# Attention layers of a spectral-convolution kernel: value weights formed later on GpSimd, the last power ahead of two additions, and VectorE sharing the last pair of units

## The chip, the cores and the metric

The kernel runs on the 8 cores of one Trainium2 chip, four cores to a die. All cores run the same program on their own share of the data: a core holds the 32 images of one batch and makes 4 x 2 of the output images of the last layer. The metric is the device time of the slowest core in microseconds (us). A core has five engines with queues of their own, which meet only through semaphores: TensorE (PE, matrix products into PSUM banks), VectorE (DVE), ScalarE (ACT), GpSimd (POOL) and SyncE (SP, which here issues every DMA). The trace also gives the clock that TensorE was granted in a stretch, as a share of full speed: 1.00 is 2.4 GHz, 0.50 is 1.2 GHz.

## What is computed

Four layers follow one another, each `x = x + layer(groupnorm(x))`. The change lies in the first two, which are attention layers on Fourier modes. Cut to what matters:

```python
xn = inorm(groupnorm(x))                       # per image
k, q = spectral_conv(xn, wK), spectral_conv(xn, wQ)
v = spectral_conv(xn, wV)
attn = softmax(q @ k.T / sqrt(d))              # 32 heads, 32 x 32 images
out = attn @ v
projd = spectral_conv(out, wP)
attention = inorm(projd + x)
m = gelu(inorm(spectral_conv(inorm(attention), wM0)) + skip)
m = inorm(spectral_conv(m, wM1) + skip)
output = inorm(m) + attention
```

Layer 2 is an upsampled leaky ReLU between two filters, layer 3 one more spectral convolution.

## The kernel before

Everything is written out by hand: one Python function for each engine, in which the order of the lines is the order of that engine's queue, and every dependence is a semaphore. All images of a batch lie in SBUF, 128 columns for each; the loop over `L` runs over the two attention layers.

**Start of a layer.** `group_norm` on VectorE takes statistics of the 32 channel groups (line 390), exchanges them through TensorE and ScalarE (`whole_round`), and normalises four quarters of the images with two instructions each (lines 411 and 412). Each quarter counts up `xn_ready`. Then VectorE takes statistics of the 32 images (line 420), TensorE transforms the quarters (949) and the columns (`columns_out`, 959), and VectorE scales the mode columns into `X2` (1362) and makes the doubled copies for the skip term (1374, 1375), which counts up `t_ready`.

**Weights, on GpSimd.** Meanwhile GpSimd forms the weights of the query-key product (`a_form`, 32 x 64 up to 128 x 288 elements) and then the value weights: eight instructions of 128 x 576 elements (607 and 680), which end in `b_form`. The value weights are then cut into three bf16 parts: ScalarE copies the high part (801), GpSimd subtracts it (686), ScalarE copies the middle part (803), GpSimd subtracts (688), ScalarE copies the low part (805). SP moves each part with four DMAs (529).

**Scores.** For each of `KJ = 9` steps j three products z of 128 x 1024 elements are needed. VectorE makes two of them (1385, one operand in PSUM); the third is VectorE's for j below `ZOWN = 2` and GpSimd's from there on (695). TensorE multiplies the three in 24 matmuls (1007). Before step 0 and after it stand the matmuls of the skip term (`skip_scores`, 991), and between steps 0 to 3 those of `xb` (975), whose four results ScalarE copies (808) and SP stores (532). The softmax follows on VectorE (1392 to 1405) with the exponential on ScalarE (810), whose table is loaded just ahead of it. Then come eight products for the skip path (TensorE 1027, VectorE 1419) and the long loop over `kp`, in which TensorE repeats the value weights (1049), VectorE multiplies (1436), GpSimd adds (705) and TensorE sums (1082). That loop needs the three parts of the value weights moved.

**End of a layer.** The last 32 images are handled as eight units of four, in four pairs q. For a pair GpSimd takes an inverse root (a power, 717), VectorE makes factors from it (`second_factors`, 375 to 1537), ScalarE applies them, eight images for a pair (880), and GpSimd adds each unit to `x` (742). VectorE adds unit 7 itself (1639). The next `group_norm` waits for `x_done`.

The waits on GpSimd's queue around the cutting of the value weights are these:

```python
gp.wait_ge(S["hi_ready"], L + 1)
nc.gpsimd.tensor_tensor(f, f, part(0), sub).then_inc(S["r1_ready"], 1)
gp.wait_ge(S["mid_ready"], L + 1)
nc.gpsimd.tensor_tensor(f, f, part(1), sub).then_inc(S["r2_ready"], 1)
```

## Time and profile before

| | |
|---|---|
| median of 3 runs | 976.83 us (976.51 to 977.42) |
| profiled execution: its own time, its span | 978.54 us, 976.8 us |
| spans of cores 0 to 7 | 976.4, 966.8, 968.6, 976.1, 976.8, 968.7, 966.3, 971.3 us |
| busy on the slowest core (4): PE, DVE, ACT, POOL | 758.4, 559.3, 262.6, 368.9 us |
| chain that ended last, by engine | PE 62%, DVE 21%, ACT 5%, POOL 4%, DMA 3% |
| mean granted TensorE clock, core 4 | 0.867 |

The own time is 1.7 us above the span: what lies around the first and the last instruction. The median of the runs is 1.7 us below the own time of the profiled execution. The chain that ended last says which engine the end waited for, step by step; the busy shares are averages over stages that have different limits.

### The profile page before, as it was taken

How to read it: one execution, taken by the hardware profiler on the slowest of the kernel's cores; microseconds unless marked ns; L12 is line 12 of the kernel's file. 1: busy time of each engine (PE TensorE's matmuls, PEld its weight loads, DVE VectorE, ACT ScalarE, POOL GpSimd, SP SyncE). 2: the span in 40 equal slices, each digit the busy share in tenths (PEclk: the TensorE clock that was granted, in tenths of full speed). 3: DMA queues.
4: the chain of work that ended last, by engine and by line, in shares of the span. 5: the costliest groups of instructions: out<-in, count | busy, mean ns of one | idle time of the engine just before them, and what ended most of it. 6: DMA issues, size and time to landing. Idle time of an engine off the chain costs nothing.

```text
span 976.8 us, 20647 instructions; the slowest of 8 cores (966.3 to 976.8 us)
## 1 busy us (share of the span) xinstructions
PE 758.4 (78%) x8412; PEld 542.7 (56%) x8412; DVE 559.3 (57%) x1552; ACT 262.6 (27%) x637; POOL 368.9 (38%) x502
## 2 busy tenths in 40 slices
PE   0676999999972488799999984059999995678666
PEld 0652766698872464756688874023444443468554
DVE  3897488667695878488847786721212113333341
ACT  0221022235755231012224755102111110432000
POOL 6774188636455945078816546200000004010000
PEclk9889799999965688799989985579999998789787
DMA  7752011110000283011100000286673100409961
GB/s 208 151 90 65 1 50 47 49 46 2 2 0 1 65 123 73 22 34 50 31 1 3 2 1 1 58 219 127 127 118 80 50 1 2 87 1 176 174 110 28
DMA packets 84619, 60.46 MB, mean 62 GB/s; under 512 B 49128, under 2 KB 69772, under 8 KB 84396
## 3 DMA queue, kind: packets, MB, share of 16 engines
q1 hardware_dynamic: 84525, 59.14, 28.2%
q8 instruction: 67, 1.10, 0.5%
q14 instruction: 27, 0.22, 0.1%
HBM read 47.30 MB, written 8.86 MB: 58 GB/s over the span
## 4 chain that ended last, share of the span: by engine, by line
PE 62%; DVE 21%; ACT 5%; issue 4%; POOL 4%; DMA 3%; SPq 1%; DVEq 0%; POOLq 0%; ACTq 0%
PE bank L1194 8%; PE bank L1082 5%; PE bank L1212 5%; PE bank L1049 5%; PE bank L1271 3%; PE bank L1289 3%; PE bank L1027 3%; PE bank L1061 3%; PE bank L1151 3%; DVE columns L1385 3%; PE bank L1199 2%; PE bank L1258 2%; PE bank L1110 2%; DVE low_columns L390 2%; ACT columns L880 2%
## 5 line engine op out<-in xcount | busy, mean ns | idle before, releaser
L705 POOL TENSOR_TENSOR columns<-columns 128x128 f32<-128x128 f32 (+1 forms) x272 | 121.1, 447 | 76.9 <-DVE columns L1436 74.9
L1436 DVE TENSOR_TENSOR columns<-bank,columns 128x384 f32<-128x384 f32 (+1 forms) x272 | 126.5, 538 | 17.1 <-PE bank L1049 17.0
L1647 DVE SCALAR_TENSOR_TENSOR columns<-bank,columns 128x512 f32<-128x512 f32 x40 | 26.1, 689 | 129.1 <-ACT columns L894 129.1
L607 POOL TENSOR_TENSOR columns<-columns 128x132 f32<-128x132 f32 (+4 forms) x70 | 56.7, 809 | 96.7 <-DVE columns L1486 86.4
L1194 PE MATMUL bank<-x_rows,up_mats 120*128 120x512 f32 x160 | 76.1, 618 | 20.3 <-DMA x_rows<-scratch_x 20.3
L762 POOL MEMSET columns<- 128x12544 f32 x1 | 10.6, 10551 | 190.8 <-DVE low_columns L1652 190.8
L334 PE MATMUL bank<-low_columns 128*128 128x8 f32 (+2 forms) x72 | 15.1, 330 | 70.3 <-DVE low_columns L390 57.5
L1049 PE MATMUL bank<-columns,low_columns 96*128 96x384 bf16 (+1 forms) x272 | 63.9, 332 | 6.3 <-DVE columns L1436 2.0
L717 POOL TENSOR_TENSOR low_columns<-low_columns 128x8 f32<-128x8 f32 (+1 forms) x32 | 64.0, 2003 | 9.2 <-DVE low_columns L363 7.3
L1194 PEld LDWEIGHTS bank<-x_rows,up_mats 120*128 120x128 f32 x160 | 29.3, 193 | 61.6 <-issue 61.6
L1082 PE MATMUL bank<-columns 128*32 128x128 f32 (+1 forms) x1632 | 59.1, 279 | 0.5 <-POOL columns L705 0.5
L865 ACT ACTIVATE columns<-bank,low_columns 128x128 f32<-128x128 f32 x128 | 48.1, 456 | 24.6 <-PE bank L1164 16.7
L334 PEld LDWEIGHTS bank<-low_columns 128*128 128x128 f32 x72 | 13.5, 263 | 72.4 <-DVE low_columns L390 39.0
L1385 DVE TENSOR_TENSOR columns<-columns,bank 128x1024 f32<-128x1024 f32 x40 | 45.9, 1213 | 8.9 <-PE bank L1007 8.9
L1212 PE MATMUL bank<-columns 128*32 128x512 f32 x448 | 49.9, 594 | 0.0
L894 ACT ACTIVATE columns<-bank 128x512 f32<-128x512 f32 x40 | 22.1, 598 | 98.5 <-PE bank L1199 98.5
L1082 PEld LDWEIGHTS bank<-columns 128*32 128x32 f32 x1632 | 40.9, 112 | 13.5 <-ACT columns L830 9.3
L1049 PEld LDWEIGHTS bank<-columns,low_columns 96*128 96x128 bf16 x272 | 21.7, 99 | 41.1 <-DVE columns L1436 35.4
L1164 PE MATMUL bank<-low_columns,columns 66*128 66x128 f32 x256 | 42.8, 320 | 0.0
L1151 PE MATMUL bank<-low_columns,columns 128*128 128x128 f32 x256 | 36.9, 287 | 5.8 <-ACT columns L871 5.7
L420 DVE BATCH_NORM_STATS2 low_columns<-columns 128x6 f32<-128x128 f32 x192 | 40.5, 281 | 1.2
L830 ACT ACTIVATE columns<-bank 128x128 f32<-128x128 f32 (+1 forms) x102 | 20.6, 274 | 70.2 <-PE bank L1082 70.0
(212 smaller groups left out, 1548.5 us busy)
## 6 DMA issues: line engine op xcount, KB each, us to landing
x_rows<-scratch_x SPq DMA_DIRECT2D x24, 418.8 KB
columns<-in_w3r SPq DMA_DIRECT2D x12, 520.0 KB, 10.9
columns<-in_w3i SPq DMA_DIRECT2D x12, 520.0 KB, 12.5
columns<-scratch_xb SPq DMA_DIRECT2D x32, 192.0 KB
scratch_xn<-columns SPq DMA_DIRECT2D x8, 512.0 KB, 3.8
columns<-scratch_xn SPq DMA_DIRECT2D x8, 512.0 KB, 11.7
low_columns<-in_w3r SPq DMA_DIRECT2D x4, 520.0 KB, 12.5
low_columns<-in_w3i SPq DMA_DIRECT2D x4, 520.0 KB, 14.2
```

What stands on the lines that cost most here:

```text
L607: link(nc.gpsimd.tensor_tensor(o, a, b_, op), gp, "pool")
L705: nc.gpsimd.tensor_tensor(form(1), form(0), form(1), add).then_inc(S["comb_ready"], 1)
L717: nc.gpsimd.tensor_tensor(r, r, at(ROOT, [[0, n]]), ALU.pow).then_inc(S["rstd_ready"], 1)
L865: last = nc.scalar.activation(sb[:, o + 128 * n:o + 128 * n + 128], bank[(3, 5)[m % 2]][:, 128 * n:128 * n + 128], ACT.Identity, bias=sb[: ...
L1049: mm(bank[REP[r]][:, 0:3 * KY * nk], sb[0:96, SEL:SEL + 512].bitcast(bf16)[:, 128 * c:128 * c + 128], moving, start=True, stop=True).then_ ...
L1082: last = mm(bank[3 + 3 * (kk % 2)][32 * r:32 * r + 32, n * part:n * part + n], sb[:, at_ + 32 * c:at_ + 32 * c + 32], at(BX + 384 * (k % N ...
L1151: last = mm(bank[0][:, 128 * j:128 * j + 128], sb[:, o:o + 128], cst(C_FA, 128), start=True, stop=True)
L1164: last = mm(bank[(3, 5)[m % 2]][:, 128 * j:128 * j + 128], sb[0:66, o:o + 128], cst(C_D, 128, 0, 66), start=True, stop=True)
L1194: mm(bank[k % 4][:, :], up_mats[0:3 * RX, 128 * shifts:128 * shifts + 128], at_part(x_rows, BLK * (k % (2 * NB)) + 3 * shifts, [[NP_, 4], ...
L1212: last = mm(bank[4][32 * block_:32 * block_ + RY, :], back(1 if block_ == 0 else 0, dq), at(o, [[NP_, 4], [1, W]]), start=dq == 0, stop=dq ...
L1385: last = v.tensor_tensor(at(ZZ + 3072 * (k % 2) + 1024 * f, [[32, 32], [1, 32]]), at(X2 + NI * (j + KJ * f), [[0, 32], [1, 32]]), pat(j // ...
L1436: v.tensor_tensor(sb[:, o:o + n], bank[(0, 1, 2, 7)[c % 4]][:, 0:n], sb[:, x:x + n], mult).then_inc(S["bx_ready"], 1)
```

## The change

In the first layer GpSimd waits for `t_ready` before it forms the value weights, and in the second for the fourth quarter of `group_norm` (`xn_ready`). The first subtraction moves behind two of the products z in the first layer, and ahead of all of them but behind `t_ready` in the second; the second subtraction moves behind the last product z in both. ScalarE copies the four results of `xb` ahead of the high part (first layer) or between the high and the middle part (second layer). SP stores `xb` between the high and the middle part. In the first layer VectorE makes all three products of steps 0 to 3. At the end of a layer GpSimd leaves units 4 and 5 until it has taken the last power, and leaves 6 and 7 to VectorE; ScalarE applies the last pair's factors to one image of unit 7 and then to unit 6, VectorE applies them to the other three images of unit 7.

```diff
-        ZOWN = 2
+        ZOWN = (4, 2)
...
+                if L == 0:
+                    gp.wait_ge(S["t_ready"], 1)
+                else:
+                    gp.wait_ge(S["xn_ready"], 4 * (L + 1))
...
-                gp.wait_ge(S["hi_ready"], L + 1)
-                nc.gpsimd.tensor_tensor(f, f, part(0), sub).then_inc(S["r1_ready"], 1)
-                gp.wait_ge(S["mid_ready"], L + 1)
-                nc.gpsimd.tensor_tensor(f, f, part(1), sub).then_inc(S["r2_ready"], 1)
...
                 gp.wait_ge(S["t_ready"], L + 1)
-                for j in range(ZOWN, KJ):
+                for j in range(ZOWN[L], KJ):
+                    if j == (6, 2)[L]:
+                        gp.wait_ge(S["hi_ready"], L + 1)
+                        nc.gpsimd.tensor_tensor(f, f, part(0), sub).then_inc(S["r1_ready"], 1)
...
+                gp.wait_ge(S["mid_ready"], L + 1)
+                nc.gpsimd.tensor_tensor(f, f, part(1), sub).then_inc(S["r2_ready"], 1)
...
-                        for k in (2 * q, 2 * q + 1)[:2 if q < NU // 2 - 1 else 1]:
+                        if q == 2:
+                            continue
+                        for k in (2 * q, 2 * q + 1) if q < 3 else (4, 5):
...
-                        for k in (2 * q, 2 * q + 1):
+                        units = ((2 * q, 4), (2 * q + 1, 4)) if q < NU // 2 - 1 else ((2 * q + 1, 1), (2 * q, 4))
+                        for k, images in units:
...
+                dve.wait_ge(S["out_factors"], NU // 2 * (L + 1))
+                L_(scale_images(HH, HH, NI - 3, NI, S5 + 13, C5 + 13))
+                dve.wait_ge(S["out_ready"], NU * L + NU - 1)
                 k = NU - 1
+                v.tensor_tensor(col(XR + 512 * k, 512), col(XR + 512 * k, 512), col(HH + 512 * k, 512), add)
                 dve.wait_ge(S["out_ready"], NU * (L + 1))
-                v.tensor_tensor(col(XR + 512 * k, 512), col(XR + 512 * k, 512), col(HH + 512 * k, 512), add).then_inc(S["x_done"], 1)
+                k = NU - 2
+                L_(v.tensor_tensor(col(XR + 512 * k, 512), col(XR + 512 * k, 512), col(HH + 512 * k, 512), add))
```

GpSimd's queue in the first layer, from the last instruction of `a_form` to the last product z, stands like this before (line, operation, what is written and read, what it waits for):

```order
L666 TENSOR_TENSOR columns<-columns 128x9x32 [waits pool_order]
L607 TENSOR_TENSOR columns<-columns 128x576 [waits v_terms]
L607 TENSOR_TENSOR columns<-columns 128x576 [waits pool_order] x6
L680 TENSOR_TENSOR columns<-columns 128x576 [waits pool_order]
L686 TENSOR_TENSOR columns<-columns 128x1728 [waits hi_ready,b_form]
L688 TENSOR_TENSOR columns<-columns 128x1728 [waits mid_ready]
L695 TENSOR_TENSOR columns<-columns 128x1024 [waits z_used,t_ready]
L695 TENSOR_TENSOR columns<-columns 128x1024 [waits z_used] x6
```

The same place of the same queue now:

```order
L667 TENSOR_TENSOR columns<-columns 128x9x32 [waits pool_order]
L608 TENSOR_TENSOR columns<-columns 128x576 [waits t_ready,v_terms]
L608 TENSOR_TENSOR columns<-columns 128x576 [waits pool_order] x6
L685 TENSOR_TENSOR columns<-columns 128x576 [waits pool_order]
L697 TENSOR_TENSOR columns<-columns 128x1024 [waits z_used,t_ready,b_form]
L697 TENSOR_TENSOR columns<-columns 128x1024 [waits z_used]
L694 TENSOR_TENSOR columns<-columns 128x1728 [waits hi_ready]
L697 TENSOR_TENSOR columns<-columns 128x1024 [waits z_used] x3
L700 TENSOR_TENSOR columns<-columns 128x1728 [waits mid_ready]
```

The two subtractions (128 x 1728) have moved behind the second and the fifth of five products z, and the eight instructions of the value weights wait for `t_ready`.

ScalarE's queue of the first layer, from the copy of the query-key weights into PSUM to the exponential, before:

```order
L795 ACTIVATE bank<-columns 128x480 [waits g_ready,a_form]
L795 ACTIVATE bank<-columns 128x384
L801 ACTIVATE columns<-columns 128x1728 [waits b_form]
L803 ACTIVATE columns<-columns 128x1728 [waits r1_ready]
L805 ACTIVATE columns<-columns 128x1728 [waits r2_ready]
L808 ACTIVATE columns<-bank 99x512 [waits xb_psum] x4
L810 ACT_TABLE_LOAD
L810 ACTIVATE columns<-columns 128x256 [waits exp_in]
```

And now:

```order
L801 ACTIVATE bank<-columns 128x480 [waits g_ready,a_form]
L801 ACTIVATE bank<-columns 128x384
L812 ACTIVATE columns<-bank 99x512 [waits xb_psum] x4
L815 ACTIVATE columns<-columns 128x1728 [waits b_form]
L817 ACTIVATE columns<-columns 128x1728 [waits r1_ready]
L819 ACTIVATE columns<-columns 128x1728 [waits r2_ready]
L821 ACT_TABLE_LOAD
L821 ACTIVATE columns<-columns 128x256 [waits exp_in]
```

What stood in front of the table load was the last copy of `xb`; now it is the copy of the low part, which waits for the second subtraction.

VectorE's queue at the end of the first layer, from the factors of the last pair to the next statistics, before:

```order
L375 TENSOR_SCALAR low_columns<-low_columns 128x8 [waits out_ready,rstd_ready]
L376 SCALAR_TENSOR_TENSOR low_columns<-low_columns 128x8 [waits dve_order]
L378 TENSOR_SCALAR low_columns<-low_columns 128x8 [waits dve_order]
L1537 TENSOR_TENSOR low_columns<-low_columns 128x8 [waits dve_order]
L1639 TENSOR_TENSOR low_columns<-low_columns,columns 128x512 [waits out_ready]
L390 BN_STATS low_columns<-low_columns 128x6 [waits x_done]
```

And now:

```order
L375 TENSOR_SCALAR low_columns<-low_columns 128x8 [waits out_ready,rstd_ready]
L376 SCALAR_TENSOR_TENSOR low_columns<-low_columns 128x8 [waits dve_order]
L378 TENSOR_SCALAR low_columns<-low_columns 128x8 [waits dve_order]
L1549 TENSOR_TENSOR low_columns<-low_columns 128x8 [waits dve_order]
L425 TENSOR_SCALAR columns<-columns,low_columns 128x128 [waits out_factors]
L425 TENSOR_SCALAR columns<-columns,low_columns 128x128 x2
L1653 TENSOR_TENSOR low_columns<-low_columns,columns 128x512 [waits out_ready,dve_order]
L1656 TENSOR_TENSOR low_columns<-low_columns,columns 128x512 [waits out_ready]
L390 BN_STATS low_columns<-low_columns 128x6 [waits x_done,dve_order]
```

Three scalings and one addition have come to VectorE; on GpSimd the additions of units 4 and 5 now stand behind the last power.

## Rows read from the trace of the kernel before

**Rows 1.** Chain that ended last, first layer: start us, us, what:

```profile
81.84 9.15 DVE columns L1385 x8
...
101.67 14.35 PE bank L1027 x64
```

**Rows 2.** Timeline of VectorE, first layer: start us, us, instructions, idle time before:

```profile
24.05 1.23 DVE L411 TENSOR_TENSOR columns<-low_columns 128x1024 f32<-128x1024 f32 x1
...
34.00 6.29 DVE L420 BATCH_NORM_STATS2 low_columns<-columns 128x6 f32<-128x128 f32 x32
...
49.26 1.32 DVE L1341 TENSOR_TENSOR low_columns<-low_columns 128x8 f32<-128x8 f32 x1
...
60.31 3.35 DVE L1375 COPY columns<-columns 128x128 f32<-128x128 f32 x1
63.58 9.12 DVE L1385 TENSOR_TENSOR columns<-columns,bank 128x1024 f32<-128x1024 f32 x8
```

**Rows 3.** Timeline of VectorE, second layer:

```profile
325.23 1.57 DVE L411 TENSOR_TENSOR columns<-low_columns 128x1024 f32<-128x1024 f32 x1
...
339.23 2.31 DVE L412 TENSOR_TENSOR columns<-columns,low_columns 128x1024 f32<-128x1024 f32 x1
...
349.53 0.25 DVE L354 SCALAR_TENSOR_TENSOR low_columns<-low_columns 128x64 f32<-128x64 f32 x1
...
359.25 3.98 DVE L1374 TENSOR_SCALAR columns<-columns 128x896 f32<-128x896 f32 x1
```

**Rows 4.** Timeline of GpSimd, both layers:

```profile
46.18 10.34 POOL L607 TENSOR_TENSOR columns<-columns 128x576 f32<-128x576 f32 x7
...
65.33 3.48 POOL L688 TENSOR_TENSOR columns<-columns 128x1728 f32<-128x1728 f32 x1 [1.75 <-ACT columns L803]
...
88.13 1.91 POOL L695 TENSOR_TENSOR columns<-columns 128x1024 f32<-128x1024 f32 x1 [0.35 <-PE bank L1007]
...
328.70 15.59 POOL L607 TENSOR_TENSOR columns<-columns 128x576 f32<-128x576 f32 x7
```

**Rows 5.** Timeline of ScalarE, first layer:

```profile
68.84 1.64 ACT L805 ACTIVATE columns<-columns 128x1728 bf16<-128x1728 f32 x1 [3.59 <-POOL columns L688]
...
81.00 1.28 ACT L810 ACT_TABLE_LOAD   x1
94.05 0.42 ACT L810 ACTIVATE columns<-columns 128x256 f32<-128x256 f32 x1 [11.78 <-DVE columns L1397]
```

**Rows 6.** Timeline of TensorE, first layer, core 4:

```profile
57.25 0.41 PE L981 MATMUL bank<-columns,low_columns 128*128 128x32 f32 x2 [3.54 <-DVE columns L1362]
...
57.72 5.35 PE L975 MATMUL bank<-columns,low_columns 128*99 128x512 f32 x8
...
68.79 3.62 PE L991 MATMUL bank<-columns 128*128 128x32 f32 x16
...
75.06 1.96 PE L975 MATMUL bank<-columns,low_columns 128*99 128x512 f32 x4
```

**Rows 7.** Stretch of core 4: us, busy of PE, PEld, DVE, ACT, POOL, granted clock, DMA:

```profile
69.00:75.00 6.00, 6.00 (x40) 4.26 (x40) 3.70 (x4) 2.46 (x3) 1.91 (x1) 0.50 0.29 69
```

**Rows 8.** Timeline of TensorE, first layer, core 5:

```profile
64.61 1.97 PE L991 MATMUL bank<-columns 128*128 128x32 f32 x16
```

**Rows 9.** Timeline of the DMA queue of SP, first layer:

```profile
59.70 13.34 SPq L529 DMA_DIRECT2D columns<-columns  x12
```

**Rows 10.** Timeline of GpSimd, VectorE and ScalarE, end of the first layer:

```profile
308.01 1.64 POOL L717 TENSOR_TENSOR low_columns<-low_columns 128x8 f32<-128x8 f32 x1
...
312.36 1.26 POOL L742 TENSOR_TENSOR low_columns<-low_columns,columns 128x512 f32<-128x512 f32 x1 [2.70 <-ACT columns L880]
...
309.69 0.23 DVE L375 TENSOR_SCALAR low_columns<-low_columns 128x8 f32<-128x8 f32 x1 [4.33 <-POOL low_columns L717]
...
313.85 0.69 DVE L1639 TENSOR_TENSOR low_columns<-low_columns,columns 128x512 f32<-128x512 f32 x1 [3.25 <-ACT columns L880]
...
310.63 3.18 ACT L880 ACTIVATE columns<-columns,low_columns 128x128 f32<-128x128 f32 x8 [3.92 <-DVE low_columns L1537]
```

More of the change, by code:

```diff
@@ L796, in _ @@
                 last.then_inc(S["a_psum"], 1)
-                act.wait_ge(S["b_form"], L + 1)
+                if L:
+                    act.wait_ge(S["b_form"], L + 1)
                 f = sb[:, BF:BF + 3 * NQ]
                 part = lambda i: sb[:, PARTS[i]:PARTS[i] + 3 * NQ // 2].bitcast(bf16)
-                nc.scalar.activation(part(0), f, ACT.Copy).then_inc(S["hi_ready"], 1)
+                if L:
+                    nc.scalar.activation(part(0), f, ACT.Copy).then_inc(S["hi_ready"], 1)
+                for u in range(4):
+                    act.wait_ge(S["xb_psum"], L * 4 + u + 1)
+                    nc.scalar.activation(sb[0:99, XB + 512 * u:XB + 512 * u + 512], bank[2 + u % 2][0:99, :], ACT.Copy).then_inc(S["xb_ready"], 1)
+                if L == 0:
+                    act.wait_ge(S["b_form"], 1)
+                    nc.scalar.activation(part(0), f, ACT.Copy).then_inc(S["hi_ready"], 1)
                 act.wait_ge(S["r1_ready"], L + 1)
@@ L875, in _ @@
                         act.wait_ge(S["out_factors"], NU // 2 * L + q + 1)
-                        for k in (2 * q, 2 * q + 1):
+                        units = ((2 * q, 4), (2 * q + 1, 4)) if q < NU // 2 - 1 else ((2 * q + 1, 1), (2 * q, 4))
+                        for k, images in units:
                             f = 8 * (q % 2) + 4 * (k % 2)
-                            for n in range(4):
+                            for n in range(images):
                                 o = HH + 512 * k + 128 * n
@@ L1002, in _ @@
                     for f, tf in enumerate((2 * KJ, 3 * KJ, 0)):
[L1003 to L1004 removed]
+                        if f == 2 and j >= ZOWN[L]:
+                            pe.wait_ge(S["z_pool_ready"], (KJ - ZOWN[0]) * L + j - ZOWN[L] + 1)
                         for r in range(4):
@@ L1383, in _ @@
                         dve.wait_ge(S["z_used"], k - 1)
-                    for f in range(3 if j < ZOWN else 2):
+                    for f in range(3 if j < ZOWN[L] else 2):
                         last = v.tensor_tensor(at(ZZ + 3072 * (k % 2) + 1024 * f, [[32, 32], [1, 32]]), at(X2 + NI * (j + KJ * f), [[0, 32], [1, 32]]),
```

14 lines of the change are left out of this document (5 added, 9 removed).

## The prediction

> **What bounds the kernel now.** I read the chain that ended last first, to see through which engines the value stage of each attention layer runs; then the timelines of VectorE and GpSimd side by side, to see where one waits for the other; then those of ScalarE and TensorE. From the fifth product of the scores on the chain is VectorE's, and behind the softmax it is TensorE's skip products up to 116.0 us [rows 1]. Ahead of the scores it is VectorE with small work that should be short and is not. A product of 8 columns took 1.32 us and a copy of 128 columns 3.35 us [rows 2], while GpSimd went through instructions of 576 columns in 1.48 us each (10.34 for 7) and subtractions of 3.48 us [rows 4]: VectorE's instruction ends when GpSimd's does. The eight instructions that normalise the quarters take 9.95 us in the first layer, where GpSimd is busy with small work (24.05 to 34.00, where the statistics begin [rows 2]), and 16.3 us in the second, beside the value weights (325.23 to 341.54 [rows 3]; GpSimd's seven take 15.59 there instead of 10.34 [rows 4]). Two kinds of VectorE work don't suffer: the statistics (32 in 6.29 us beside GpSimd's `a_form`) and the products with one operand in PSUM (1.14 each, eight in 9.12, beside the subtraction at 65.33 us) [rows 2, 4]. GpSimd doesn't suffer from those products either: 1.91 us for a product z [rows 4].
>
> **The change in the first layer.** TensorE had finished the column matmuls at 53.71 (57.25 less 3.54 idle [rows 6]) and waited for VectorE, whose factors were held up by the value weights. With these gone, the last scaling follows TensorE by about 0.5 us, so TensorE goes on at 54.2 instead of 57.25, 3.0 earlier. VectorE's copy at 60.31 loses its 3.1 us of waiting, so `t_ready` comes at 63.66 - 6.1 = 57.5. Now TensorE is late: its eight `xb` matmuls (5.35 [rows 6]) and the first half of the skip term (1.97 [rows 8]) run until 62.0, where step 0 began at about 67.0 (63.58 + 3 x 1.14 [rows 2]). Gain at step 0: 5.0. The two products that VectorE takes over (2 x 1.14) cost nothing: VectorE's first eight end at 72.70, and the next had to wait for TensorE's step 1, which ends where `xb` begins at 75.06 [rows 2, 6]. GpSimd's value weights (8 x 1.41 = 11.3 us from 57.5) end at 68.8, before TensorE has done step 2.
>
> Most of this is given back. Before, the exponential ended at 94.47 [rows 5], 12.6 us after step 3 was done (81.84 [rows 1]). Now GpSimd does, from step 3 on, the product of step 5 (1.91), the first subtraction (3.48), three products (5.73) and the second subtraction (3.48) [rows 4]; ScalarE's copy of the low part (1.64), the table load (1.28) and the exponential (0.42) follow [rows 5]. That is 17.9 us, 5.3 more: the load was done at 82.3, hidden behind VectorE's work, and now stands in the open behind the copy. VectorE's own softmax steps, some with two operands in SBUF, wait for the second subtraction too, but not longer than this chain. Net -0.3 to -0.5.
>
> The Trainium skill (ScalarE: Activation LUTs, What ACT_TABLE_LOAD costs) adds a drain of about 1.38 us to the load's 1.28. By that each layer would lose so much more and the sum below would be 2.8 us higher; the trace shows no more than 1.28 (ScalarE is idle for 11.78 before 94.05, that is from 82.27 on, where the load of 81.00 ends [rows 5]), and I use that.
>
> The clock decides the rest. On core 4 the granted clock fell to 0.50 behind the 3.54 us of idle TensorE, and again for the second half of the skip term and step 1: 3.62 us for 16 matmuls, clock 0.50 from 69 to 75 us [rows 6, 7]. Core 5 took 1.97 for the same 16 [rows 8]. The change removes the long idle and most of the short one ahead of step 0. If the clock stays at 1.00, four `xb` matmuls take 1.96 us [rows 6], eight 3.9 instead of 5.35, so step 0 starts with its product at 57.5 + 3.4 = 60.9 (1.1 earlier), the second half of the skip term saves 1.65 and step 1 about 1.2: +3.9, in all +3.5. Between -0.5 and +3.5 I take +2.0: the slow cores had the falls, and the idle that preceded them goes.
>
> **In the second layer** the normalising loses its contention: 16.3 - 9.95 = 6.35; I take 6.0, as `a_form` may still touch the first instruction. The value weights now begin with the last quarter, 11.3 us long, beside the statistics (6.29, no cost) and then beside the small instructions behind them. Those reached the variance 8.2 us after the quarters (349.78 less 341.54 [rows 3]); now each waits for an end of a GpSimd instruction, and the last gets through when GpSimd is done, at 11.6: 3.4 later, 3.0 of it on TensorE's column matmuls. The doubled copies no longer meet a subtraction (3.98 us at 359.25 [rows 3], nearly all of it the 3.48 of GpSimd), which gives 3.3 to `t_ready`, but TensorE's `xb` again stands ahead of step 0: net between -0.8 and +1.0, taken as 0. At the end of the scores the last product z of GpSimd ends at 90.04 in the first layer's times [rows 4]; the second subtraction, the copy, the load and the exponential then take until 96.9 instead of 94.47: -2.4. The clock: up to +4.0 as above, or -3 where TensorE's longer wait for the variance lets it fall ahead of the column matmuls, which would then run at half speed; I take +1.5. Second layer: 6.0 - 2.4 + 1.5 = +5.1.
>
> **The end of each layer, twice.** VectorE has the variance of the last pair at 305.36 (309.69 less 4.33), but GpSimd's power, 1.64 us, starts at 308.01 behind two additions [rows 10]. Ahead of them it ends at about 307.05, 2.6 earlier. Then GpSimd adds units 4 and 5, 1.26 each [rows 10], while VectorE makes the factors in four small instructions; where two of them wait for an addition, the factors come 0.95 earlier than now, where none does 2.6. ScalarE's share falls from eight images to five (3.18 to 2.0: 1.2), and VectorE's scalings and first addition lie beside that. GpSimd's next small work may cost 0.4. So 0.95 + 1.2 - 0.4 = 1.7, bounds 1.0 and 3.6. Two layers: +3.4. The Trainium skill (SBUF — State Buffer, Who interferes with whom) lets whichever starts first hold the shared port for its whole instruction; by that alone each of the four could wait, both layers would give about 2.5 together and the time would be 0.9 higher.
>
> SP's store of `xb` goes ahead of eight part transfers, and these and the loads behind them come later. Twelve transfers took 13.3 us [rows 9]; eight from the end of the exponential, about 9 us, still land ahead of 116.0 [rows 1]. Nothing. If that cover were gone, the repeats of the value weights would wait by the difference.
>
> **Sum.** +2.0 + 5.1 + 3.4 = 10.5 us. The profiled span is 976.8, its own time 978.54; the median of the runs is 976.83, 1.7 below its own time, and so the sum is taken from it: 966.3.
>
> **The rivals.** (a) The clock falls where it fell, or newly ahead of the second layer's column matmuls. For it: core 4 fell twice [rows 6, 7], and the short matmuls of the skip term follow one another still. First layer -0.5, second 3.6 to 0.6, ends 3.4: 970.3 to 973.3. (b) The clock stays at 1.00 on every core: 3.5 + 7.6 + 3.4 = 14.5, so 962.3, and with factors that don't wait down to 958.5. Core 5 shows that it can. (c) Slower: GpSimd is slowed by VectorE's PSUM products, beside which it now does nearly all its work. In the first layer it has 11.3 + 5 x 1.91 + 2 x 3.48 = 27.8 us from 57.5 to the last subtraction, with 3.3 of ScalarE behind; all else gives 8.5, so from a factor of 1.5 on (57.5 + 41.7 + 3.3 = 102.5 against 94.47) the kernel is slower; at 1.7 it ends at 982. Against it stand 3.48 and 1.91 us beside just such products. (d) The change moves the contention and no more: the small instructions behind the second layer's statistics take back 3.0, the columns at low clock 3.0, the softmax 2.4, the ends give only 2: 975 to 977. For it: the last subtraction does stand in front of the exponential in both layers.
>
> **How the numbers follow.** My case, 963 to 969.5: 0.50. (a) 0.20, (b) 0.18, (c) 0.06, (d) 0.06. The range 959 to 973 takes in the first three but for the edges of (a) and (b), and leaves out about 0.15. About 0.2%, 2 us, is what a measurement of this kernel tells from no change: faster 0.88, same 0.06, slower 0.06.
>
> **What would show it.** Eight normalising instructions of about 10 us in the second layer too; no small VectorE instruction above 1 us in the first layer ahead of `t_ready`, but several in the second behind the statistics; the exponential directly behind a table load behind the copy of the low part, in the first layer within 4 us of its old time; the next layer's statistics 1 to 3.6 us nearer to the variance of the last pair. I am wrong if the skip term runs at 0.50 on the slowest core in both layers, if GpSimd's 576-column instructions beside the PSUM products take over 1.6 us, or if the repeats wait for the parts.

## The result and the profile after

The changed kernel takes 969.76 us (median of 8 runs, 966.51 to 975.25) where the kernel before takes 977.57 (8 runs): ratio 0.9922 with a 95% interval of 0.9902 to 0.9942. That is 7.8 us where 10.5 were forecast. The profiled execution is one of the quicker ones: 967.23 us of its own with a span of 965.4, against 978.54 and 976.8 before, a difference of 11.3. Which of the two numbers is "the gain" is the question of this study. In some executions of any of these kernels one die runs slower at a lower granted clock; ratios and means of cores leave these executions out, medians and numbers of runs count them. First the cores after (span, mean granted clock):

```profile
core 0: 965.3 us, clock 0.870
core 1: 953.8 us, clock 0.876
...
core 4: 965.4 us, clock 0.869
```

All cores do the same work, and they lie up to 11.6 us apart. Core 4 is the slowest here as it was before, so its timelines can be laid beside each other.

**First layer.** VectorE, then GpSimd, VectorE's last step ahead of the exponential, and ScalarE (start, us, instructions, idle time before):

```profile
34.16 6.28 DVE L420 BATCH_NORM_STATS2 low_columns<-columns 128x6 f32<-128x128 f32 x32
...
55.35 0.21 DVE L1387 COPY columns<-columns 128x128 f32<-128x128 f32 x1
```

```profile
55.70 10.36 POOL L608 TENSOR_TENSOR columns<-columns 128x576 f32<-128x576 f32 x7 [9.60 <-DVE columns L1387]
...
77.33 3.48 POOL L694 TENSOR_TENSOR columns<-columns 128x1728 f32<-128x1728 f32 x1
80.76 5.66 POOL L697 TENSOR_TENSOR columns<-columns 128x1024 f32<-128x1024 f32 x3
86.37 3.65 POOL L700 TENSOR_TENSOR columns<-columns 128x1728 f32<-128x1728 f32 x1
```

```profile
88.40 1.90 DVE L1409 TENSOR_TENSOR columns<-columns,low_columns 128x256 f32<-128x256 f32 x1
...
90.05 1.64 ACT L819 ACTIVATE columns<-columns 128x1728 bf16<-128x1728 f32 x1 [7.56 <-POOL columns L700]
91.71 1.28 ACT L821 ACT_TABLE_LOAD   x1
93.01 0.42 ACT L821 ACTIVATE columns<-columns 128x256 f32<-128x256 f32 x1
```

The copy that took 3.35 us [rows 2] takes 0.21, and no small instruction ahead of `t_ready` is longer than 0.69. GpSimd's value weights start where `t_ready` is signalled and take as long as before [rows 4], with VectorE's PSUM products beside them. At the end stands the serial chain that was forecast: the second subtraction holds up VectorE's last softmax step ahead of the exponential (1.90 instead of 0.43) and ScalarE's copy; load and exponential follow the copy. The exponential ends at 93.43, 1.0 earlier than before [rows 5]. The Trainium skill (ScalarE: Activation LUTs, What ACT_TABLE_LOAD costs) adds a drain of 1.38 us to a load; here the copy ends at 91.69, the load at 92.99, and the exponential begins at 93.01, so this trace shows no drain beyond the 1.28.

TensorE in the same layer. Step 0 of the scores starts at 59.00 (before, 67.1), but the clock falls with it: the granted clock is 0.50 from 60 to 68 us, and the second half of the skip term takes 3.62 us, as it did before [rows 6].

```profile
52.28 0.41 PE L993 MATMUL bank<-columns,low_columns 128*128 128x32 f32 x2 [0.69 <-DVE columns L1374]
...
59.00 2.13 PE L1019 MATMUL bank<-columns 128*32 128x256 f32 x24 [0.89 <-DVE columns L1397]
61.06 3.62 PE L1003 MATMUL bank<-columns 128*128 128x32 f32 x16
```

**Second layer**, VectorE and TensorE after, and under them three rows of TensorE before:

```profile
328.66 1.32 DVE L411 TENSOR_TENSOR columns<-low_columns 128x1024 f32<-128x1024 f32 x1
...
338.46 6.29 DVE L420 BATCH_NORM_STATS2 low_columns<-columns 128x6 f32<-128x128 f32 x32
344.66 1.28 DVE L1347 SCALAR_TENSOR_TENSOR low_columns<-low_columns 128x8 f32<-128x8 f32 x1
...
349.34 1.12 DVE L353 TENSOR_TENSOR low_columns<-low_columns 128x64 f32<-128x64 f32 x1
350.50 0.24 DVE L354 SCALAR_TENSOR_TENSOR low_columns<-low_columns 128x64 f32<-128x64 f32 x1
```

```profile
344.80 0.64 PE L334 MATMUL bank<-low_columns 128*128 128x32 f32 x4 [1.51 <-DVE low_columns L420]
345.37 2.79 PE L971 MATMUL bank<-low_columns,columns 128*64 128x52 f32 x64
350.80 1.07 PE L340 MATMUL bank<-low_columns 128*128 128x32 f32 x4 [2.64 <-DVE low_columns L354]
351.80 6.15 PE L971 MATMUL bank<-low_columns,columns 128*64 128x52 f32 x128
...
366.80 1.97 PE L1003 MATMUL bank<-columns 128*128 128x32 f32 x16
```

```profile
347.91 0.64 PE L334 MATMUL bank<-low_columns 128*128 128x32 f32 x4 [0.80 <-DVE low_columns L420]
...
351.04 3.94 PE L959 MATMUL bank<-low_columns,columns 128*64 128x52 f32 x128
...
369.28 3.62 PE L991 MATMUL bank<-columns 128*128 128x32 f32 x16
```

The eight normalising instructions take 9.8 us (328.66 to 338.46) instead of 16.3 [rows 3]. The value weights now lie beside the statistics, which don't notice, and beside the small instructions behind them (8 and 64 columns), four of which take 1.1 to 1.3 us each: from the quarters to the variance it is 12.3 us (338.43 to 350.74), 4.1 more than before. TensorE waits 1.51 us for the statistics, its clock falls (0.56 from 346 to 350 us, 0.50 from 350 to 354), and after another wait of 2.64 the last 128 column matmuls take 6.15 us; before, the same 128 took 3.94. In the scores it is the other way round: the clock is 1.00 from 365 to 380 us, and the second half of the skip term takes 1.97 us where it took 3.62 before.

**End of the first layer**, GpSimd and VectorE after, and VectorE's next statistics before:

```profile
310.25 1.63 POOL L721 TENSOR_TENSOR low_columns<-low_columns 128x8 f32<-128x8 f32 x1 [2.88 <-DVE low_columns L363]
311.85 2.48 POOL L748 TENSOR_TENSOR low_columns<-low_columns,columns 128x512 f32<-128x512 f32 x2
```

```profile
310.00 0.17 DVE L363 TENSOR_SCALAR low_columns<-bank 128x8 f32<-128x8 f32 x1 [1.11 <-PE bank L340]
311.92 1.22 DVE L375 TENSOR_SCALAR low_columns<-low_columns 128x8 f32<-128x8 f32 x1 [1.75 <-POOL low_columns L721]
313.17 1.18 DVE L376 SCALAR_TENSOR_TENSOR low_columns<-low_columns 128x8 f32<-128x8 f32 x1
314.38 0.24 DVE L378 TENSOR_SCALAR low_columns<-low_columns 128x8 f32<-128x8 f32 x1
...
317.72 1.45 DVE L390 BATCH_NORM_STATS2 low_columns<-low_columns 128x6 f32<-128x128 f32 x7
```

```profile
314.58 6.30 DVE L390 BATCH_NORM_STATS2 low_columns<-low_columns 128x6 f32<-128x128 f32 x32
```

The power starts at once, and the additions hold up two of the four small instructions that make the factors. From the variance (310.17) to the next statistics it is 7.55 us; before, from 305.36 to 314.58, 9.22: 1.67 gained where 1.7 was forecast. In the second layer it is 1.52; both numbers are the same within 0.06 on all eight cores.

**Where nothing was changed.** From the product ahead of the skip products to the statistics of the second layer's input, core 4 took 217.5 us before (97.07 to 314.58) and 221.7 after (96.03 to 317.72), although 1.67 us of the end were won in there. The place is in the MLP, where TensorE waits for ScalarE's first Gelu. TensorE before, and under it two stretches from 236 us on (busy times of five engines, then the granted clock, then DMA); the same of after:

```profile
236.61 1.16 PE L1151 MATMUL bank<-low_columns,columns 128*128 128x128 f32 x8 [1.89 <-ACT columns L871]
237.61 1.06 PE L1164 MATMUL bank<-low_columns,columns 66*128 66x128 f32 x8
```

```profile
236.00:240.00 4.00, 3.28 (x34) 2.92 (x34) 3.81 (x22) 2.99 (x8) 3.29 (x4) 1.00 0.02 6
240.00:244.00 4.00, 4.00 (x53) 3.79 (x53) 3.55 (x17) 2.57 (x8) 2.84 (x5) 1.00 0.00 0
```

```profile
236.88 1.77 PE L1163 MATMUL bank<-low_columns,columns 128*128 128x128 f32 x8 [1.89 <-ACT columns L882]
238.44 1.91 PE L1176 MATMUL bank<-low_columns,columns 66*128 66x128 f32 x8
```

```profile
236.00:240.00 4.00, 3.12 (x16) 3.13 (x16) 3.81 (x21) 1.95 (x5) 3.29 (x4) 0.65 0.02 6
240.00:244.00 4.00, 4.00 (x32) 3.42 (x33) 2.16 (x11) 2.56 (x7) 1.53 (x4) 0.50 0.00 0
244.00:248.00 4.00, 4.00 (x32) 3.76 (x28) 2.13 (x10) 0.60 (x1) 2.77 (x4) 0.57 0.00 0
```

The wait is the same 1.89 us in both. Before, the clock stayed at 1.00 behind it; after, it fell to 0.50 and came back only in the third stretch. The stretch from the MLP's first statistics to its last took 70.6 us on core 4 before and 76.4 after, 5.8 more. Over the eight cores it is 70.6 to 71.0 on four before and on four after, and 73.5 to 76.4 on the others. So this is no work of the change; it meets some cores and not others.

### The profile page after: what moved, and what is told of

Read it like the earlier page. It is cut to its first block, busy times and chain, and to the rows that moved or that the text cites. A ratio compares the mean times of both kernels' runs of the same rounds, so it can differ in the third digit from the quotient of the medians.

```text
span 965.4 us, 20651 instructions; the slowest of 8 cores (953.8 to 965.4 us)
## 1 busy us (share of the span) xinstructions
PE 753.8 (78%) x8412; PEld 543.1 (56%) x8412; DVE 558.6 (58%) x1562; ACT 260.0 (27%) x631; POOL 357.2 (37%) x498
## 4 chain that ended last, share of the span: by engine, by line
PE 62%; DVE 19%; POOL 6%; ACT 6%; issue 4%; DMA 2%; SPq 1%; DVEq 0%; POOLq 0%
PE bank L1206 8%; PE bank L1094 5%; PE bank L1224 5%; PE bank L1061 5%; PE bank L1283 3%; PE bank L1039 3%; PE bank L1163 3%; PE bank L1073 3%; PE bank L1301 3%; PE bank L1211 2%; DVE low_columns L390 2%; DVE columns L1448 2%; PE bank L1122 2%; PE bank L1131 2%; PE bank L1019 2%
## 5 line engine op out<-in xcount | busy, mean ns | idle before, releaser
L709 POOL TENSOR_TENSOR columns<-columns 128x128 f32<-128x128 f32 (+1 forms) x272 | 121.5, 449 | 74.3 <-DVE columns L1448 72.4
L1448 DVE TENSOR_TENSOR columns<-bank,columns 128x384 f32<-128x384 f32 (+1 forms) x272 | 126.6, 537 | 16.8 <-PE bank L1061 16.6
L608 POOL TENSOR_TENSOR columns<-columns 128x132 f32<-128x132 f32 (+4 forms) x70 | 51.2, 732 | 118.1 <-DVE columns L1498 88.6
L1206 PEld LDWEIGHTS bank<-x_rows,up_mats 120*128 120x128 f32 x160 | 29.2, 192 | 60.2 <-issue 60.2
L1397 DVE TENSOR_TENSOR columns<-columns,bank 128x1024 f32<-128x1024 f32 x42 | 48.2, 1216 | 6.4 <-PE bank L1019 6.4
L1301 PE MATMUL bank<-columns 128*32 128x64 f32 x780 | 25.8, 298 | 17.8 <-issue 16.9
## 6 DMA issues: line engine op xcount, KB each, us to landing
columns<-scratch_xn SPq DMA_DIRECT2D x8, 512.0 KB, 11.3
low_columns<-in_w3r SPq DMA_DIRECT2D x4, 520.0 KB, 11.3
```

What stands on the lines that cost most here:

```text
L608: link(nc.gpsimd.tensor_tensor(o, a, b_, op), gp, "pool")
L709: nc.gpsimd.tensor_tensor(form(1), form(0), form(1), add).then_inc(S["comb_ready"], 1)
L1206: mm(bank[k % 4][:, :], up_mats[0:3 * RX, 128 * shifts:128 * shifts + 128], at_part(x_rows, BLK * (k % (2 * NB)) + 3 * shifts, [[NP_, 4], ...
L1301: last = mm(bank[k % 8][32 * r:32 * r + 32, 64 * col:64 * col + 64], sb[:, x:x + 4 * KR], at(WB[c] + kx, [[65, NO * KR]]), start=True, sto ...
L1397: last = v.tensor_tensor(at(ZZ + 3072 * (k % 2) + 1024 * f, [[32, 32], [1, 32]]), at(X2 + NI * (j + KJ * f), [[0, 32], [1, 32]]), pat(j // ...
L1448: v.tensor_tensor(sb[:, o:o + n], bank[(0, 1, 2, 7)[c % 4]][:, 0:n], sb[:, x:x + n], mult).then_inc(S["bx_ready"], 1)
```

## The experiments

Nine kernels were run. Two numbers are given for each: the ratio to the kernel before from the same chip, which goes by the slowest core, and the mean span of the eight cores over the same runs, which a fall of the clock on one core moves only by an eighth. The kernel before has a mean of 969.5 to 971.5 in three batches, with the slowest core 5.5 above it. The changed kernel has 960.5, which is 9.0 to 11.0 less, 10.0 by the middle, and its slowest core lies 7.7 above.

| kernel | median us (runs) | ratio (95% interval) | mean of cores | before, same batch |
|---|---|---|---|---|
| e1_tail | 974.71 (12) | 0.9961 (0.9943 to 0.998) | 967.1 | 971.5 |
| e2_second | 977.53 (12) | 0.9989 (0.9967 to 1.0012) | 970.1 | 971.5 |
| e3_first | 982.74 (13) | 1.0033 (1.0017 to 1.005) | 972.6 | 971.5 |
| e4_exp | 964.04 (6) | 0.9856 (0.9824 to 0.9887) | 956.4 | 971.5 |
| e5_gelu | 959.89 (5) | 0.9814 (0.98 to 0.9827) | 953.8 | 970.4 |
| e6_split | 964.59 (5) | 0.9854 (0.9839 to 0.9869) | 956.0 | 970.4 |
| e7_late | 961.78 (6) | 0.9849 (0.9815 to 0.9883) | 954.8 | 970.4 |
| e8_best | 958.5 (4) | 0.9812 (0.9784 to 0.984) | 949.8 | 969.5 |
| e9_fill | 973.38 (10) | 0.9957 (0.9937 to 0.9977) | 963.0 | 969.5 |

The second table cuts each profiled execution at the same starts: the statistics of the normalised quarters, step 0 of the scores, the product ahead of the skip products, the MLP's first statistics (of the sum `projd + x`) and its last (the start of the series on its result). Each number is the mean over the eight cores, in us. It is one execution for each kernel, and one can be off: the mean spans of the two profiled executions, 971.4 before and 958.6 after, lie 12.8 apart where all runs give 10.0.

| stretch | before | after | e1 | e2 | e3 | e4 | e5 | e6 | e7 | e8 | e9 |
|---|---|---|---|---|---|---|---|---|---|---|---|
| layer 1: statistics to step 0 | 32.5 | 25.1 | 31.6 | 31.7 | 25.2 | 25.5 | 25.2 | 25.1 | 25.0 | 24.9 | 25.0 |
| step 0 to skip products | 29.4 | 33.7 | 30.1 | 28.8 | 35.0 | 28.8 | 28.8 | 31.4 | 30.2 | 29.1 | 34.3 |
| to the MLP's first statistics | 99.5 | 100.3 | 100.7 | 101.0 | 100.3 | 100.8 | 100.9 | 100.9 | 101.1 | 99.5 | 99.6 |
| to its last statistics | 73.3 | 73.1 | 72.2 | 71.5 | 74.4 | 72.1 | 71.8 | 73.5 | 71.4 | 71.0 | 73.8 |
| to the statistics of layer 2 | 72.6 | 64.6 | 71.5 | 66.9 | 72.5 | 64.6 | 64.6 | 64.6 | 64.6 | 64.6 | 64.6 |
| layer 2: statistics to step 0 | 24.9 | 26.8 | 24.7 | 27.1 | 25.0 | 26.8 | 26.9 | 23.7 | 23.7 | 23.5 | 25.8 |
| step 0 to skip products | 29.4 | 29.2 | 29.7 | 29.8 | 29.3 | 26.8 | 26.8 | 29.4 | 30.0 | 28.0 | 29.2 |
| to the MLP's first statistics | 101.4 | 98.9 | 100.5 | 100.1 | 101.7 | 101.4 | 101.3 | 100.1 | 100.6 | 101.3 | 99.9 |
| to its last statistics | 70.6 | 71.3 | 70.9 | 73.5 | 72.4 | 70.6 | 70.5 | 71.0 | 72.8 | 71.4 | 72.8 |
| to the end | 401.6 | 399.1 | 399.8 | 402.8 | 400.5 | 399.1 | 399.3 | 398.7 | 399.0 | 398.7 | 398.6 |

**The parts alone.** e1_tail has only the end of the layers:

```diff
-                        for k in (2 * q, 2 * q + 1)[:2 if q < NU // 2 - 1 else 1]:
+                        if q == 2:
+                            continue
+                        for k in (2 * q, 2 * q + 1) if q < 3 else (4, 5):
```

> The kernel before with the change to the end of each layer alone (GpSimd's last power ahead of the additions, VectorE's share of the last pair). Theory (contention removed in three places, of which this is one): variance to next statistics 7.5 us instead of 9.2 in both layers, so about 3.4 us off the slowest core: 974.2, ratio 0.9965. Rival 1 (the end of the layers is what made the whole gain, the moved value weights give nothing): about 970, ratio 0.992. Rival 2 (the slowest core is set by where the granted clock falls, and 1.7 us twice is lost in that): 976 to 978, ratio 0.999 to 1.000, though the stretch itself is shorter.

0.9961, and a mean of 967.1, 4.4 less. The theory's 3.4 lies in the interval; rival 1 (970) and rival 2 (no gain) fall. VectorE's four small instructions take 1.22, 1.18, 0.24 and 0.17 us there, as in the changed kernel, and the way from the variance to the next statistics is as short as there in both layers.

e2_second moves the weights in the second layer alone:

```diff
+                if L:
+                    gp.wait_ge(S["xn_ready"], 4 * (L + 1))
...
+                    if (0, 1)[L] and j == (6, 2)[L]:
+                        gp.wait_ge(S["hi_ready"], L + 1)
+                        nc.gpsimd.tensor_tensor(f, f, part(0), sub).then_inc(S["r1_ready"], 1)
```

> The kernel before with the value weights and subtractions moved in the second layer alone; first layer and ends of the layers as before. Theory: the eight normalising instructions take 9.8 us instead of 16.3, statistics to variance 12.3 instead of 8.2; from the statistics' start to the skip products of the second layer 76.9 us instead of 83 on the slowest core: 971 to 973, ratio 0.994 to 0.995. Rival (the contention is only carried over to the instructions behind the statistics, and the serial chain subtraction, copy, table load, exponential takes the rest): 976 to 978.

0.9989: the total is the rival's. The stretches are not: normalising gives 5.7 (72.6 to 66.9), statistics and softmax take 2.6 back (54.3 to 56.9), a net of 3.1. What eats it is the stretch between the MLP's first and last statistics of the second layer, 73.5 instead of 70.6, with 73.5 to 76.4 on five of eight cores and nothing changed in it, and 1.2 behind it. There the granted clock was 0.81 for 40 to 51 us from 864 to 870 us on, on cores 0, 1, 4 and 5, a level that the kernel before had for 9 to 15 us on every core and the traces of the changed kernel and of e3 to e9 don't have; these four took 403.9 to 405.4 us to the end, the others 399.5 to 402.3. The theory missed the time; it had no term for that.

e3_first moves them in the first layer alone:

```diff
+                if L == 0:
+                    gp.wait_ge(S["t_ready"], 1)
...
-        ZOWN = 2
+        ZOWN = (4, 2)
```

> The kernel before with the value weights, the products z and the subtractions moved in the first layer alone. Theory: step 0 of the scores starts 5 to 8 us earlier, but the exponential, now behind second subtraction, low copy and table load, ends only 0 to 3 us earlier: 975 to 977, ratio 0.997 to 1.000. Rival (the first layer's contention is the larger part of the gain): 971 to 972.5. Rival (the serial chain costs more than the contention gave): 978 to 980.

1.0033, slower, as its last rival had it, but not by its mechanism: step 0 is 7.3 us earlier and the way from there to the skip products 5.6 longer, a net gain of 1.7. Two stretches of the MLP behind it are 1.1 and 1.8 longer. The three parts alone give 4.7 us by the mean of cores, together 10.0; 1.2 of the difference is a true interaction (the stretch up to layer 2's statistics shrinks by 1.1 and 5.7 alone, by 8.0 together), of the rest the largest piece is the second layer's MLP, where the three parts alone are 5.0 us longer in sum and the whole change 0.7, with nothing changed in it.

**The serial chain.** e4_exp puts the second subtraction behind the softmax and the low copy behind the exponential:

```diff
-                act.wait_ge(S["r2_ready"], L + 1)
-                nc.scalar.activation(part(2), f, ACT.Copy).then_inc(S["lo_ready"], 1)
                 act.wait_ge(S["exp_in"], L + 1)
                 nc.scalar.activation(sb[:, SC:SC + 256], sb[:, SC:SC + 256], ACT.Exp).then_inc(S["exp_ready"], 1)
+                act.wait_ge(S["r2_ready"], L + 1)
+                nc.scalar.activation(part(2), f, ACT.Copy).then_inc(S["lo_ready"], 1)
...
+                gp.wait_ge(S["attn_ready"], L + 1)
                 gp.wait_ge(S["mid_ready"], L + 1)
```

> The changed kernel with the second subtraction behind the softmax (GpSimd waits for attn_ready) and the copy of the low part behind the exponential on ScalarE, in both layers. Theory (the forecast gain of the first layer went into the serial chain second subtraction, copy, table load, exponential): the load is hidden again, VectorE's softmax steps wait for nothing; skip products 4 us earlier in the first layer (at 92 instead of 96.0), 2.5 earlier in the second: 963 to 964, ratio 0.986 to 0.987. Rival 1 (the parts are now late, and the repeats of the value weights wait for them): 968 to 972. Rival 2 (the slowest core's clock falls decide, and earlier softmaxes are lost in them): 967 to 970.

964.04, as the theory had it. ScalarE, VectorE and TensorE of its slowest core:

```profile
88.66 0.42 ACT L820 ACTIVATE columns<-columns 128x256 f32<-128x256 f32 x1 [5.44 <-DVE columns L1410]
...
88.20 0.42 DVE L1410 TENSOR_TENSOR columns<-columns,low_columns 128x256 f32<-128x256 f32 x1
...
91.68 3.62 PE L1030 MATMUL bank<-columns,low_columns 128*128 128x32 f32 x16 [4.54 <-DVE columns L1418]
110.45 0.81 PE L1062 MATMUL bank<-columns,low_columns 96*128 96x384 bf16 x4
```

The exponential follows VectorE by 0.04 us with no load between, and the repeats at 110.45 wait for no part. From step 0 to the skip products it is 4.9 us less in the first layer and 2.4 less in the second. The 2.4 are not kept: the next stretch is 2.5 longer (98.9 to 101.4; longer on all eight cores). On core 4, whose rows were read, the clock falls behind the first repeats, and 24 of the small matmuls there take 1.42 us where the changed kernel took 0.86.

**The wait in the MLP.** e5_gelu adds to that a Gelu of one column in each layer, so that the table is loaded early:

```diff
+                act.wait_ge(S["attn_ready"], L + 1)
+                nc.scalar.activation(sb[:, SC:SC + 1], sb[:, SC:SC + 1], ACT.Gelu)
```

> The kernel of e4_exp with one more instruction on ScalarE in each layer: a Gelu of one column behind the low copy, once the softmax is done, so that the Gelu table's load lies there and not ahead of the first real Gelu in the MLP, where TensorE stands still for 1.89 us. In the profiles so far the stretch from the MLP's first statistics to the last of its first half took 70.6 us on some cores and 73.5 or 76.4 on others, with the granted clock at 0.50 for 6 to 10 us behind that stall. Theory (which core is slowest is decided by such falls behind stalls, not by the change's own steps): the stall shrinks to about 0.6 us, the stretch is 69.3 to 70 us on every core; two layers give 2.6 us of their own and the slowest core up to 3 more: 958 to 961.5 against 964.0 of e4_exp. Rival 1 (the falls come behind other stalls all the same): 961.5 to 963. Rival 2 (the load is paid elsewhere, for instance ahead of ScalarE's row copies): 964 to 966.

959.89: the time is the theory's, its path only in part. ScalarE in the first layer and TensorE in the MLP, core 0:

```profile
94.16 1.28 ACT L824 ACT_TABLE_LOAD   x1
...
225.65 1.16 PE L1166 MATMUL bank<-low_columns,columns 128*128 128x128 f32 x8 [0.47 <-ACT columns L885]
...
230.10 0.39 PE L1113 MATMUL bank<-low_columns 66*128 66x8 f32 x2 [1.38 <-DVE low_columns L1490]
```

The wait of 1.89 is 0.47, but a few matmuls on TensorE waits 1.38 for VectorE, which had waited for one of GpSimd's powers, so that the stretch is not shorter where the clock stays (70.5). Where it falls the stretch is 72.9 to 73.2 instead of 76.4, in the second layer none of the eight falls, and the slowest core lies 4.3 us above the mean instead of 6.3. The forecast 1.3 per layer from the load itself did not come.

**The second layer's statistics.** e6_split runs four of the eight instructions beside the statistics and four behind `t_ready`, e7_late all eight behind `t_ready`; both on top of e4_exp, with the first layer's order of the rest.

```diff
                     tt(col(tmp), col(a), col(c), mult)
+                    if o == fr:
+                        gp.wait_ge(S["t_ready"], L + 1)
```

> The kernel of e4_exp with the second layer arranged as the first, but for the start of the value weights: four of the eight GpSimd instructions run beside the statistics, the other four behind t_ready. Theory (behind the statistics VectorE's small instructions are held up 4 us by the value weights, TensorE's wait of 2.64 us lets the clock fall, and the column matmuls take 6.15 us instead of 3.94): from statistics to the first score step 21 to 22 us instead of 26.8, the steps 23 to 24 instead of 21.9 because z and subtraction are later: 960.5 to 962 against 964.0 of e4_exp. Rival 1 (the steps lose all that the statistics gain): 963.5 to 965. Rival 2 (the column matmuls run at half clock though TensorE no longer waits): from statistics to step 0 still 24 us or more, 963 to 966.

> The kernel of e4_exp with the second layer arranged wholly as the first: all eight instructions of the value weights behind t_ready. Theory: from statistics to the first score step 21 to 22 us as in e6_split, but the products z and the first subtraction come 5.6 us later than there and TensorE waits for GpSimd by 2 to 4 us: 962.5 to 965 against 964.0 of e4_exp. Rival (the end of the value weights is hidden in either case): as e6_split, 960.5 to 962.

964.59 and 961.78, against 964.04; the ratios, 0.9854 and 0.9849 against 0.9856, are the same within their intervals. From the statistics to step 0 both take 23.7 (e4_exp 26.8; the theory wanted 21 to 22), and both lose it again up to the skip products (29.4 and 30.0 instead of 26.8): rival 1 of e6_split. The steps, 21.9 us on every core in e4_exp, take 23.3 to 23.7 on most cores, where TensorE waits for products z of GpSimd behind the first subtraction, and 28.0 at the low clock on two cores of e6_split and three of e7_late. That e7_late is no slower shows that the end of the value weights is hidden: its rival. TensorE of e6_split, core 4:

```profile
336.28 0.64 PE L334 MATMUL bank<-low_columns 128*128 128x32 f32 x4 [1.48 <-DVE low_columns L420]
...
339.53 1.06 PE L340 MATMUL bank<-low_columns 128*128 128x32 f32 x4
340.52 5.88 PE L969 MATMUL bank<-low_columns,columns 128*64 128x52 f32 x128
```

VectorE's held-up instructions are gone and with them the wait of 2.64, yet the columns take 5.88: the clock has already fallen behind the wait of 1.48 for the statistics (0.50 from 338 to 342 us), nearly as rival 2 had it. On seven of the eight cores of either kernel the columns took 5.5 to 5.9 us, on one 3.94.

**Filling the wait.** e9_fill is the changed kernel with four unused matmuls (eight passes in the trace) in the second layer's wait:

```diff
+                if L:
+                    for _ in range(4):
+                        mm(bank[4][:, 0:512], cst(C_FA, 128), sb[:, XA:XA + 512], start=True, stop=True)
                 pe_var(pe, 32)
```

> The changed kernel with four matmuls of 128x512 into a bank that is free then, in the second layer alone, where TensorE waits 2.64 us for the variance behind the statistics; they compute nothing that is used. Theory (the wait lets the clock fall, and that doubles the column matmuls behind it): the 128 column matmuls take 3.9 to 4.2 us instead of 6.15, from statistics to the first score step 24.5 to 25 us instead of 26.8 on all cores; the time 967 to 970 against 969.8, within what runs differ. Rival (the clock falls all the same, for another reason): 6.1 us and 26.8 or more.

```profile
335.73 4.29 PE L980 MATMUL bank<-columns,low_columns 128*128 128x512 f32 x8
339.86 0.53 PE L340 MATMUL bank<-low_columns 128*128 128x32 f32 x4
340.32 3.94 PE L971 MATMUL bank<-low_columns,columns 128*64 128x52 f32 x128
```

With TensorE busy the clock comes back, and the columns take 3.94 on all eight cores. The filling takes some 4.2 us where 2.64 were free, so the stretch is 25.8, not 24.5 to 25. The time, 973.38, is outside the theory's range: 1.0 us won here, while the mean of cores lies 6.5 below its own kernel before, the changed kernel's 9.0 to 11.0. Two untouched stretches of the MLP are 0.7 and 1.5 longer, the one behind the second layer's skip products 1.0. The first of these stretches ends ahead of the filler, where the two kernels are the same, so differences of this size come from one execution to the next; that the filler causes the falls behind it is not shown, and why the kernel is slower stays open.

**A version that beats both.** e8_best is e5_gelu with the split of e6_split, both subtractions behind the softmax, in the second layer two steps with all products z on VectorE, as in e5_gelu, where e6_split has four, and the first loads of `xb` ahead of the middle and low parts:

```diff
                 gp.wait_ge(S["attn_ready"], L + 1)
+                gp.wait_ge(S["hi_ready"], L + 1)
+                nc.gpsimd.tensor_tensor(f, f, part(0), sub).then_inc(S["r1_ready"], 1)
```

> The kernel of e5_gelu with, in the second layer, four of the eight instructions of the value weights beside the statistics and four behind t_ready; in both layers both subtractions behind the softmax, so that the products z on GpSimd follow one another; SyncE's first three loads of xb go ahead of the transfers of the middle and low parts. Theory: from statistics to the first score step of the second layer 23.9 us instead of 26.9; the steps 21.4 to 21.9 in both layers instead of 23.3 and 21.9, since TensorE no longer waits for z behind a subtraction: 955 to 957.5 against 959.9 of e5_gelu. Rival 1 (the parts land later than the skip products end and the repeats wait): 958 to 962. Rival 2 (steps at half clock, 28.0 us, on the slowest core, as in e7_late): 959 to 962.

958.5, 1.4 less than e5_gelu by the median, inside what the two intervals leave open, and 1 us above the theory's range. The repeats wait for no part, so rival 1 falls. The mean of cores is 19.7 below the kernel before (e5_gelu: 16.6): the 3 us are there, and the slowest core, on which some score steps ran at the low clock (0.52 from 61 to 68 us; 25.1 us in both layers instead of 22.6 and 21.9), kept half of them. That is rival 2 in a milder form.

## Why the prediction came out as it did

**The first layer, +2.0.** By the trace of core 4 it is +1.2 (63.1 to 61.9 us from statistics to skip products), by the mean of cores 3.1 (61.9 to 58.8); both lie between the bounds. That they are so near is luck, as two terms missed in opposite directions. Step 0 came 8.1 us earlier on core 4 (67.1 to 59.0), not 5.0: TensorE came 1.3 earlier to the mean's matmuls (45.83 to 44.51), ahead of the value weights; its wait of 0.73 for the variance was gone; and about 1.1 is the clock during `xb`, an estimate from the eight matmuls that took 3.65 us instead of 5.35. The serial chain took 4.2 us (4.9 to 9.1 from the last step to the skip products), which e4_exp gives back. The clock of the steps, for whose sake I took +2.0 and not -0.5, gave nothing: by the mean of cores the steps took 24.5 us before and 24.7 after, on five cores 23.3, on the two slowest 28.0 (before, 26.7 and 25.1); a spread of 4.7 where I had 3.9.

**The second layer, +5.1.** Normalising +6.5 (I had 6.0), statistics -4.1 (-3.4), the doubled copies +3.3 as forecast, softmax -2.4 (-2.4). **The step that missed is the clock there, for which I took +1.5.** Ahead of step 0 it fell on all eight cores, and the columns took 2.0 to 2.3 us more; my bound of -3 held that, my choice did not. In the scores it went as I had hoped: the steps took 21.9 us on every core, where the mean of cores had been 24.5, so 2.6 were won. Together that is +0.5 by the mean of cores. I had seen the wait for the variance; I had not seen that quicker quarters lengthen the wait ahead of it, for the statistics (0.80 before on core 4, 1.51 after), behind which the fall begins (e6_split). By the mean of cores 6.3 of 8.0 were won ahead of the statistics (1.7 belong to the end of the layer), 1.7 lost up to the skip products, and 2.5 won behind them (101.4 to 98.9), where no forecast term stood; the sum is 7.1. They seem to go with the softmax's 2.4: the kernels with the serial chain in this layer (the changed one, e2_second, e9_fill) have 98.9 to 100.1 there, those without it 100.1 to 101.7. So the terms that I had summed gave 4.6 up to the skip products, and what came behind them is luck.

**The end of each layer, +1.7.** 1.67 in the first and 1.52 in the second, and e1_tail has the same with nothing else changed. The Trainium skill (SBUF — State Buffer, Who interferes with whom) lets whichever starts first hold the shared port; the trace agrees: of the four small instructions two waited, the first for the addition begun at 311.85, 0.07 us ahead of it. Two is what I had chosen between none and four; but GpSimd had just two additions there, which end at 314.33, ahead of the third instruction at 314.38, so this does not show that an instruction can get by without waiting.

**SP's transfers, nothing.** The loads of `xb` go out from 94.28 us, and the first repeat at 114.80 waits for nothing.

**The rivals.** (b) falls: the clock did not stay at 1.00 on any core. (c) falls: GpSimd's 576-column instructions take 1.48 us beside the PSUM products, under the 1.6 that I had named as a sign of being wrong. (d) was right about the place, not about the size. (a) is nearest to the measured 969.76, 0.5 away, but not by its account: the fall ahead of the second layer's columns came on every core, while that layer gained more than its 0.6 to 3.6, and in the first layer only two cores had the whole price of the low clock. One sign of being wrong came half: on the slowest core the skip term ran at 0.50 in the first layer (3.62 us) and at 1.00 in the second (1.97).

**From the sum to the time.** Terms that I read on one core add up to 10.5, and the mean of cores fell by 10.0, the profiled execution by 11.3. The median of the time, which goes by the slowest core, fell by 7.8. That 10.5 and 10.0 agree is luck in part: in the sum of the stretches the first layer and the place behind the second layer's skip products give more than I had, and one execution gives more than all runs. I had taken the sum off the slowest core as if the cores kept their distance; they spread from 5.5 to 7.7 us above the mean. Over the 64 spans of the eight runs a core is 8.5 us longer for every 0.01 of mean granted clock less (correlation -0.91), so the spread goes with the clock. Why the same wait of 1.89 us is followed by a fall on one core and not on another, and why the profiled executions of e2_second and e9_fill have more of them, stays open.

## What to carry to other kernels

Work out a change by its stretches, and compare stretches over all cores: the slowest core of one execution adds 3 to 6 us of chance for each fall of the clock that a wait elsewhere may or may not bring. When a helper's work is moved behind a step, look at what it then stands in front of; here a table load that had been hidden came into the open, and moving the second subtraction behind the softmax and one copy behind the exponential gave back the 4.2 us that the chain had cost in the first layer. Speeding up one engine can lengthen another's next wait: here quicker quarters took TensorE's wait for the statistics from 0.80 to 1.51 us, and such waits of TensorE, of 1.5 to 1.9 us, were followed by 2 to 6 us of loss where the clock fell.

## What was not expected of the hardware

A wait of 1.89 us cost nothing on core 4 before and 5.8 us after. Statistics of 32 times 128 columns took 6.29 us beside GpSimd's 576-column instructions, unchanged, while an 8-column instruction with one SBUF input and a factor for each partition took 1.22 us instead of 0.24 beside an addition. Matmuls that nobody uses, put into a wait, took 2.2 us off the column matmuls behind them.
